# A five-stage graph network on one core: block transfers shared out between SyncE and ScalarE, one-hots and edge scaling moved off VectorE

## What was changed

Line numbers of the kernel after are two to four higher. Five edits:

1. `BY_ACT` gets B: its one-hots are made by ScalarE.
2. Block transfers are shared out anew. In C ScalarE stores `X2` only, SyncE stores `H4`. In D SyncE loads the own rows and stores, and ScalarE loads `x`, four slots ahead and not five. In E SyncE stores, ScalarE does not. No queue has over two a slot.
3. `edge_scale` multiplies the four entries of `hot` for each edge (32 numbers a partition and group) in place of the rows; the clip becomes a Relu by ScalarE behind the squares.
4. In D `turn` and `evacuate` run seven slots ahead, not six.
5. The bias product of A comes last and covers the four runs of 64 columns that have a bias, 256 in place of 512.

```diff
-BY_ACT = ("C", "E",)
+BY_ACT = ("B", "C", "E",)
...
+        by_scalar = tag in ("A", "B", "C")
...
             own_ahead, x_ahead = lead if relational else 5, 8 if chained else norm_lead + 3
-            steps(sp, [*([(fetch_block(h_of, hb, own_in, turn_out if relational else whole, relational), own_ahead)] if own else []),
-                       *([(fetch_block(x_of, xb, x_in, summed if chained else mixed, chained), x_ahead)] if x_of else []),
-                       *([(store(sp), 0)] if relational else [])])
+            steps(sp, [*([(fetch_block(sp, h_of, hb, own_in, turn_out if relational else whole, relational), own_ahead)] if own else []),
+                       *([(fetch_block(sp, x_of, xb, x_in, summed if chained else mixed, chained), x_ahead)] if x_of and not relational else []),
+                       *([(store(sp), 2 if chained else 0)] if not by_scalar else []), *([(store_normed(sp), 0)] if norm else [])])
...
-                nc.tensor.matmul(ps_mix[u % 2][:, :], keepers["ones3"][:, :], keepers[bias][:, :], start=True, stop=False, skip_group_check=True)
                 for j in range(2):
-                    mm = nc.tensor.matmul(ps_mix[u % 2][:, j * 256:(j + 1) * 256], turned[:, u % 2, j, :],
-                                          keepers[weights][:, :, :, :].rearrange("p c s d -> p (c s d)"), start=False, stop=(j == 1), skip_group_check=True)
+                    nc.tensor.matmul(ps_mix[u % 2][:, j * 256:(j + 1) * 256], turned[:, u % 2, j, :],
+                                     keepers[weights][:, :, :, :].rearrange("p c s d -> p (c s d)"), start=(j == 0), stop=False, skip_group_check=True)
+                mm = nc.tensor.matmul(ps_mix[u % 2][:, :].rearrange("p (c s d) -> p c s d", s=2, d=D)[:, :, 1, :], keepers["ones3"][:, :],
+                                      keepers[bias][:, :].rearrange("p (c s d) -> p c s d", s=2, d=D)[:, :, 1, :], start=False, stop=True, skip_group_check=True)
...
-                steps(pe, [(transpose, 13, "pair"), (front, 5), (multiply, 12, "pair"), (turn, 6)])
+                steps(pe, [(transpose, 13, "pair"), (front, 5), (multiply, 12, "pair"), (turn, 7)])
...
-                nc.scalar.activation(edge_sq[:, :, :], far[:, bass.ds(g * G + 1, G), 0:D], ACT.Square).then_inc(edge_squared, 1)
+                rows = far[:, bass.ds(g * G + 1, G), 0:D]
+                nc.scalar.activation(edge_sq[:, :, :], rows, ACT.Square).then_inc(edge_squared, 1)
+                until(act, edge_squared, g + 1)
+                act.sem_inc(taken, 1)
+                nc.scalar.activation(rows, rows, ACT.Relu).then_inc(edge_clipped, 1)
...
-                steps(act, [(kinds_evacuate, 13, "pair"), (evacuate, 6), (receive, 12, "pair"), *([(placing, 7)] if by_act else [])])
+                steps(act, [(kinds_evacuate, 13, "pair"), (evacuate, 7), (receive, 12, "pair"), *([(placing, 7)] if by_act else []), (fetch_block(act, x_of, xb, x_in, mixed), 4)])
+                land(act, x_in, 1, 4)
             elif norm:
-                steps(act, [(root, 1), (squares, 2), (placing, 7), *of_edges, (store(act), 2), (store_normed(act), 0)])
+                steps(act, [(root, 1), (squares, 2), (placing, 7), *of_edges, (store(act), 2)])
...
             def edge_scale(g):
                 until(dve, edge_inverse, g + 1)
-                rows = far[:, bass.ds(g * G + 1, G), 0:D]
-                v.scalar_tensor_tensor(out=rows, in0=rows, scalar=0.0, in1=edge_st[:, 0, 3, :].unsqueeze(2).to_broadcast([128, G, D]),
-                                       op0=ALU.max, op1=ALU.mult).then_inc(edge_scaled, 1)
+                dve.sem_inc(taken, 1)
+                until(dve, edge_clipped, g + 1)
+                picks = hot[:, bass.ds(g * G + 1, G), :]
+                v.tensor_tensor(picks, picks, edge_st[:, 0, 3, :].unsqueeze(2).to_broadcast([128, G, C]), ALU.mult).then_inc(edge_scaled, 1)
```

More of the change, by code:

```diff
@@ L556, in phase @@
         if edge_norm:
-            edge_total, edge_centred, edge_squared, edge_varied, edge_rooted, edge_inverse, edge_scaled = (
-                sem(q(n)) for n in ("edge_total", "edge_centred", "edge_squared", "edge_varied", "edge_rooted", "edge_inverse", "edge_scaled"))
+            edge_total, edge_centred, edge_squared, edge_clipped, edge_varied, edge_rooted, edge_inverse, edge_scaled = (
+                sem(q(n)) for n in ("edge_total", "edge_centred", "edge_squared", "edge_clipped", "edge_varied", "edge_rooted", "edge_inverse", "edge_scaled"))
         if degrees:
@@ L636, in store, with fetch_block, stage @@
             return stage
+        def fetch_block(eng, t, dst, arrived, used, first_only=False):
+            def stage(n, u, r):
+                b = eng.value_load(ids[0:1, 3 if first_only else 0, bass.ds(n, 1)], min_val=0, max_val=NB + U)
+                until(eng, used[u], r)
+                eng.dma_start(dst[:, u, :], view(io[t])[bass.ds(b, 1), :, :].rearrange("b p w -> (b p) w")).then_inc(arrived[u], 16)
+            return stage
         def store_normed(eng):
```

26 lines of the change are left out of this document (8 added, 18 removed).

## What the kernel has to compute

```python
edge_index = jnp.stack([src, dst])
h = jnp.maximum(_layernorm(x, axis=-1), 0.0)
x = x + _L0_gnn_ref(h, ...)          # two SAGE layers
h = jnp.maximum(_layernorm(x, axis=-1), 0.0)
x = x + _L1_gnn_ref(h, edge_index)   # sum of h[src] per dst
h = jnp.maximum(_layernorm(x, axis=-1), 0.0)
x = x + _L2_gnn_ref(h, edge_index, edge_type_8, weight, self_loop_w)
h = jnp.maximum(_layernorm(x, axis=-1), 0.0)
x = x + _L3_gnn_ref(h, edge_weight, edge_index)   # weighted sum
```

## Baseline

| what | value |
|---|---|
| median of three runs | 4758.53 us |
| the profiled execution, its span | 4764.02 us, 4762.2 us |
| placing the edges | 1142 us |
| A, B, C, D, E | 643, 689, 842, 839, 607 us |
| TensorE, VectorE busy | 71%, 74% of the span |
| ScalarE, GpSimd busy | 31%, 65% |
| mean granted TensorE clock | 0.874 |
| DMA | 112 GB/s over the span |

### Its profile

The page is one execution under the profiler, slowest core; times in us unless marked ns, Lnnn a source line. Parts: engine busy times, 40 slices in busy tenths (PEclk is TensorE's granted clock), DMA queues, the critical chain, the costliest instruction groups (busy, mean ns, idle before and its releaser), DMA issues. The chain is left out here.

```text
span 4762.2 us, 96046 instructions
## 1 busy us (share of the span) xinstructions
PE 3403.8 (71%) x16137; PEld 2469.3 (52%) x16137; DVE 3514.3 (74%) x9598; ACT 1459.8 (31%) x3623; POOL 3077.8 (65%) x2754
## 2 busy tenths in 40 slices
PE   4888888812999994555545656565899999657777
PEld 3444444411777773333334444443788888545556
DVE  6888888832999986877877888886677777556665
ACT  1222222200333220000005555554333333156666
POOL 2777777777777707888837777300888881077772
PEclk9777777755999997988888898988999999979999
DMA  1222222201555544555543444333344443334444
GB/s 41 90 94 85 91 93 85 85 11 44 159 159 159 160 136 116 147 142 143 145 122 105 125 126 124 111 103 100 99 126 124 126 125 109 101 92 123 121 121 116
DMA packets 536419, 533.48 MB, mean 112 GB/s; under 512 B 107794, under 2 KB 485906, under 8 KB 536340
## 3 DMA queue, kind: packets, MB, share of 16 engines
q1 hardware_dynamic: 255284, 252.16, 17.6%
q10 hardware_dynamic: 193248, 214.52, 12.8%
q0 software_dynamic: 87808, 66.01, 8.0%
HBM read 288.61 MB, written 243.70 MB: 112 GB/s over the span
## 5 line engine op out<-in xcount | busy, mean ns | idle before, releaser
L672 POOL DMA_INDIRECT far<-X,edges x784 | 836.2, 1067 | 509.2 <-POOLq L48 270.8
L672 POOL DMA_INDIRECT far<-Y,edges x784 | 919.5, 1173 | 357.3 <-issue 227.1
L672 POOL DMA_INDIRECT far<-H,edges x392 | 516.3, 1317 | 414.7 <-POOLq L48 295.4
L699 PE MATMUL B_ps_sum<-B_spread,B_place 128*128 128x256 f32 x1278 | 378.6, 440 | 312.2 <-issue 147.6
L152 POOL DMA_INDIRECT placed_dst<-load,row x392 | 401.7, 1025 | 189.6 <-issue 119.3
L699 PEld LDWEIGHTS B_ps_sum<-B_spread,B_place 128*128 128x128 f32 x1278 | 258.1, 216 | 432.6 <-issue 256.6
L152 POOL DMA_INDIRECT placed_src<-load,row x392 | 402.6, 1027 | 119.5 <-issue 119.5
L351 DVE SCALAR_TENSOR_TENSOR junk<-iota,blk,acc 128x208 f32<-128x208 f32 x784 | 333.5, 426 | 155.8 <-PE acc L213 133.7
L699 PE MATMUL A_ps_sum<-A_spread,A_place 128*128 128x260 f32 x1278 | 318.0, 385 | 155.3 <-DVE A_spread L870 154.2
L696 PE MATMUL C_ps_sum<-C_xb,ident 128*128 128x256 f32 x418 | 160.8, 470 | 356.2 <-DVE C_spread L870 229.7
L699 PE MATMUL C_ps_sum<-C_spread,C_place 128*128 128x256 f32 x1254 | 358.0, 429 | 0.0
(11 more groups left out here) (247 smaller groups left out, 7881.6 us busy)
## 6 DMA issues: line engine op xcount, KB each, us to landing
D_hb<-H SPq DMA_DIRECT2D x216, 128.0 KB
E_xb<-X SPq DMA_DIRECT2D x216, 128.0 KB
A_hb<-S SPq DMA_DIRECT2D x213, 128.0 KB
B_hb<-S SPq DMA_DIRECT2D x213, 128.0 KB
D_xb<-X SPq DMA_DIRECT2D x213, 128.0 KB
B_xb<-in_x SPq DMA_DIRECT2D x212, 128.0 KB
C_xb<-X SPq DMA_DIRECT2D x212, 128.0 KB
out_x<-E_agg ACTq DMA_DIRECT2D x210, 128.0 KB
```

Source lines behind the costliest of these rows:

```text
L672: nc.gpsimd.indirect_dma_start(out=far[:, c + 1, 0:D], out_offset=None, in_=io[rows_of][0:NB * BLK, :], in_offset=bass.IndirectOffsetOnAxi ...
L699: mm = nc.tensor.matmul(p[:, 0:sums], place[:, u, k, :], rows.rearrange("p c d -> p (c d)"), start=(k == 0 and not relational and not chai ...
```

## Timing with the edit

New time over old: 0.939, so faster.

The changed kernel takes 4467.44 us (median of four runs; the kernel before took 4757.06 in the same series). The ratio is 0.939, with a 95% interval of 0.9372 to 0.9409: 290 us less. The forecast was 4502 us, 256 less. One of the four runs was disturbed (5385.73 us at a granted clock of 0.554) and is in no ratio; the median of the other three is 4467.23. The profiled run took 4467.23 us, with a span of 4465.4.

The account below looks back on a forecast made before the run. Limits by stage: A TensorE and VectorE, B and E GpSimd's gathers, C ScalarE's queue, D TensorE with SyncE nearly full. Savings 2 + 94 + 109 + 51 + 0 = 256 off 4764.0, less 5.5, gave 4502 us; range 4415 to 4620.

Parts of the forecast that it names:

- -2 forecast: Stage A: bias product on half the columns saves 2 us, bounds 0 and 40.
- gets nothing shorter, so TensorE will wait for the spread instead: Stage A: VectorE's loop is as long as TensorE's and stays so, hence only 2 us gained.
- A: period still 2.91: Sign for stage A: VectorE's time per slot stays at 2.91 us.
- -94 forecast: Stage B: faster gathers at 2.72 us a slot save 89 us, slots behind the last gather 5; bounds 5 and 140.
- Rival 1: Stage B: the spread alone keeps gathers slow, so B gains only 5 us; whole 4591 us; chance 0.14.
- rival 5: Stage B: each gather takes 2.17 us, 968 us instead of 533; whole 4937 us, slower; chance 0.02.
- -109 forecast: Stage C: moved H stores and smaller edge scaling save 2.18 us in each of 50 loops; bounds 0 and 150.
- VectorE busy over 90%: Sign for stage C: VectorE becomes the limit and is busy over 90%.
- Rival 2: Stage C: VectorE and ScalarE hand-overs set another limit, half the gain; whole 4557 us; chance 0.11.
- -51 forecast: Stage D: earlier turn saves 0.26 us in each of 196 slots until the spread is late; bounds 0 and 84.
- with three it would hold the gain to a third: Stage D: SyncE, if left with three blocks a slot instead of two, would limit D's gain to a third.
- rival 4: Stages E and C: SyncE's order makes VectorE wait 1.15 us every slot, 478 us; whole 4980 us, slower; chance 0.03.

Follow-up runs that it names:

- b_place_dve: Changed kernel with B's one-hots made by VectorE again: B 682.5 us, whole 4543.13 us, ratio 0.9545 to the kernel before.
- b_dummy_two: Changed kernel plus an unused VectorE comparison with two SBUF inputs ahead of B's spread: B 673.4 us, whole 4548.54 us.
- c_h_by_act: Changed kernel with C's H stores issued by ScalarE again: C 880.6 us, whole 4634.95 us.
- rows_scaled: Changed kernel with VectorE scaling and clipping the gathered rows again, ScalarE's Relu left out: C 734.8 us, E 605.9, whole 4499.6.
- d_x_by_sp: Changed kernel with D's x blocks loaded by SyncE again, turn left at seven slots ahead: D 832.0 us, whole 4540.4 us.
- e_store_act: Changed kernel with E's stores issued by ScalarE again: E 599.2 us, whole 4462.52 us.

## Afterwards

### Why the prediction was right, and where it was wrong

**A missed: -2 forecast, +16 measured.** The step that failed is that VectorE's loop "gets nothing shorter, so TensorE will wait for the spread instead", with bounds of 0 and 40 us of gain. TensorE did come to stand behind the spread, as said. But the range left out a loss: VectorE's own loop, which was taken as a fixed 2.91 us a slot, grew to 3.00. "A: period still 2.91" was the sign to watch, and it went the other way. The only loss that was priced, a slow strided output, is not what happened: the narrow product took 0.28 us.

**B held: -94 forecast, -90 measured.** The mean gather was to be 1.06 us and is 1.057, the pace 2.72 us a slot as taken; the wait for gathers stays. Rival 1, that the spread alone keeps the gathers slow, falls: they went from 1282 to 1057 ns with the spread in place, and b_place_dve brings them back. The size rested on C and E as the stages that already lacked the one-hot on VectorE. That A had it, with gathers of 1068 ns, was not looked at; the forecast holds for B, but the reason that it gives, L861 by itself, is too simple. The 5 us for the slots behind the last gather did not come: these took 67.7 us before and 66.2 after.

The Trainium skill (GPSIMD Engine Reference, Key points) says that VectorE instructions with two SBUF inputs contend with GpSimd. These runs agree in direction: a comparison with two inputs costs 184 ns a gather between b_dummy_two and the change, and a one-input sum costs none. Yet B keeps four instructions a slot with two SBUF inputs, and its median gather is 970 ns, with the shortest at 940. Read as the prediction read it, that each such instruction holds every gather, the rule would have left B at 689 us; rival 5 was its extreme. The measurement decides against that reading.

**C held in its mechanism: -109 forecast, -134 measured.** The loop is what was priced, and c_h_by_act and rows_scaled show both of its causes. From the first to the last centring of a group, 48 loops apart, the kernel before takes 3211.8 - 2490.4 = 721.4 us, 15.03 a loop, and the changed one 3032.0 - 2414.8 = 617.2, 12.86 a loop: 2.17 less, where 2.18 were forecast. That is 104 of the 134 us. The other 30 are in the slots behind the last group, 106.8 us before and 77.3 after. The term that was missing is this one: the sum had multiplied by the loops with edges and had nothing for the end of a stage, where ScalarE was as much the limit (a root with 2.64 us of issue ahead of it at 3263.62). "VectorE busy over 90%" was too high: it is 605.87 of 709 us, 85%. Rival 2, another limit at half the gain, did not come: VectorE's waits for ScalarE's squares, 49.4 us before, are gone from its list.

**D held in its mechanism: -51 forecast, -87 measured.** The 0.43 us ahead of L692 went. 0.26 of it was to be won until the spread is late, and 0.30 a slot were, 58.7 us. The spread is no bound: TensorE waits 0.3 us for it in the whole stage, so the wait that was to take the place of the old one did not come, and TensorE is full instead. The remaining 28 us are the end of the stage again, which the sum lacked. SyncE's round was read from one slot, 3.63 us; over four slots it is 3.73. That "with three it would hold the gain to a third" is what d_x_by_sp measures: of the 58.7 us in the products it keeps 15.5, a quarter; and with the end of the stage, 7 of 87.

**E held**: 603.7 us, and by the parts that were forecast. From the first gather to the last it takes 15 us less (10 forecast), and behind the last gather 14 more (8 forecast). The gathers fell to 1004 ns from 1042, and VectorE waits for out_x in 44 places where it was 15 before, 50.2 us against 17.4, a mild form of rival 4. It costs nothing that shows: e_store_act halves it, and E moves by less than it does between kernels that leave it alone.

In the stages the misses are +18, +4, -25, -36 and -1, together some -40: A's loss and the two uncounted ends of stages partly cancel. Against the median it is 35 us, since the forecast took 5.5 us off for the profiled execution.

### What to carry to other kernels

Price the end of a stage by itself: where the main work has run out, another queue is often the limit, and here 57 of the 220 us that C and D gave lay at the end of each, behind the last group of edges in C and the last product by type in D. A change of two parts on two limits of almost the same height (TensorE's wait and SyncE's three blocks, both some 3.7 us a slot) gives little by halves; before undoing or dropping one of them as useless, test the pair. And an engine that is taken off the limit does not leave the others as they were: it comes earlier, and what it then collides with is part of the price.

### What the hardware showed that was not expected

- Less work on TensorE made the stage longer by 16 us, with no wait recorded on the engine that slowed down. In VectorE's row the sum behind the spread starts later, 0.87 us after the spread's start in the mean against 0.80, when TensorE's front starts there; the mechanism is open.
- VectorE's loop of four slots in A has three of 2.76 to 2.83 us and one of 3.32, in the kernel with the wide bias as in the one before. Some 0.5 us is lost once in four slots, 28 us over the stage; that it is the loop's turn is likely from its period and was not tested. SyncE's rounds at the end of D have the same period: 3.51 to 3.63 us three times, then 4.06.
- One more VectorE instruction with one input made B 20 us shorter in two kernels, and C 7 to 8 us longer, in which nothing was edited.
- The same comparison ahead of the same kind of spread goes with gathers of 1068 ns in A and 1290 in B, where two more two-input instructions stand right ahead of it.
- A block transfer with its register loads and waits takes some 1.2 us of SyncE's time (3.51 for three, 2.36 for two), of which 0.33 to 0.36 is its own row in the trace.
